# Patch stage of an eight-core vision tower: five unequal pieces, absolute features on ScalarE, one maximum on VectorE

**Trace summary.** The page is one execution under the profiler, slowest core; times in us unless marked ns, Lnnn a source line. Parts: engine busy times, 40 slices in busy tenths (PEclk is TensorE's granted clock), DMA queues, the critical chain, the costliest instruction groups (busy, mean ns, idle before and its releaser), DMA issues. The chain is left out here.

```text
span 376.3 us, 5941 instructions; the slowest of 8 cores (369.9 to 376.3 us)
## 1 busy us (share of the span) xinstructions
PE 303.5 (81%) x2379; PEld 170.9 (45%) x2379; DVE 208.8 (55%) x327; ACT 113.8 (30%) x248; POOL 92.5 (25%) x71
## 2 busy tenths in 40 slices
PE   1898777963885968787788999899999949699983
PEld 1764346741332433333357535444454514457552
DVE  5799987589999699999957321121221111011113
ACT  1100023589985757675502300100000000000012
POOL 1000333013679997566612000000000000000000
PEclk9999999695899899999999789999999987789999
DMA  7999400899998041300005999999999999999960
GB/s 185 295 336 242 92 0 2 250 307 326 345 345 311 1 170 82 127 0 0 0 0 180 316 326 329 344 347 337 347 336 343 344 343 301 341 340 335 347 243 24
DMA packets 12036, 86.89 MB, mean 231 GB/s; under 512 B 1580, under 2 KB 2332, under 8 KB 3368
## 3 DMA queue, kind: packets, MB, share of 16 engines
q1 hardware_dynamic: 11852, 86.39, 70.1%
q10 hardware_dynamic: 156, 0.11, 0.1%
HBM read 86.27 MB, written 0.22 MB: 230 GB/s over the span
## 5 line engine op out<-in xcount | busy, mean ns | idle before, releaser
L842 POOL TENSOR_TENSOR flow<-flow,c_row 128x864 f32<-128x864 f32 x31 | 62.4, 2015 | 31.2 <-DVE flow L964 30.7
L599 PE MATMUL psum<-flow,ident 128*128 128x432 f32 x128 | 57.2, 572 | 14.7 <-POOL flow L842 14.0
L964 DVE TENSOR_TENSOR_SCAN flow<-decay,psum 128x864 f32<-128x864 f32 x32 | 62.5, 1953 | 1.1
L1386 DVE TENSOR_TENSOR share<-psum,owner 128x288 f32<-128x288 f32 x16 | 7.3, 457 | 77.1 <-PE psum L1289 77.1
L762 ACT ACTIVATE decay<-dt,a_neg 128x280 f32<-128x280 f32 x96 | 43.5, 518 | 17.4 <-DVE flow L964 12.9
L1340 ACT ACTIVATE ys<-psum 128x192 f32<-128x192 f32 x16 | 5.3, 331 | 139.1 <-PE psum L1281 139.1
L599 PEld LDWEIGHTS psum<-flow,ident 128*128 128x128 f32 x128 | 22.7, 196 | 35.9 <-POOL flow L842 21.0
L950 DVE TENSOR_TENSOR psum<-dtu,psum 128x864 f32<-128x864 f32 x32 | 34.0, 1061 | 5.9 <-PE psum L579 2.9
L1235 PE MATMUL psum<-early_slots,xs 128*16 128x384 f32 x252 | 33.9, 521 | 0.4 <-PEq L1041 0.4
L1368 DVE COPY rows<-psum 128x384 f32<-128x384 f32 x16 | 8.9, 558 | 41.7 <-PE psum L1235 41.7
L1289 PE MATMUL psum<-ys,share 128*72 128x192 f32 x128 | 25.0, 340 | 7.2 <-ACT ys L1340 7.2
(11 more groups left out here) (221 smaller groups left out, 395.5 us busy)
## 6 DMA issues: line engine op xcount, KB each, us to landing
early_slots<-in_experts SPq DMA_DIRECT2D x42, 1152.0 KB, 29.2
late_slots<-in_experts SPq DMA_DIRECT2D x12, 1152.0 KB, 20.5
middle_slot<-in_experts SPq DMA_DIRECT2D x6, 1152.0 KB, 28.3
early_slots<-in_x_rest SPq DMA_DIRECT2D x4, 1512.0 KB, 20.1
w_slot<-in_experts SPq DMA_DIRECT2D x2, 1152.0 KB, 35.7
late_slots<-in_experts SPq DMA_DIRECT2D x2, 768.0 KB, 34.7
pack<-in_pack SPq DMA_DIRECT2D x1, 1201.5 KB
early_slots<-in_x_own SPq DMA_DIRECT2D x1, 864.0 KB, 8.4
```

What stands on the lines that cost most here:

```text
L599: last = nc.tensor.matmul(bank(mem, Y_BANK[d] + a, HALF), mem.ident, half(mem.flow[u % FLOWS], a), start=n == 0, stop=n == NS - 1)
L842: nc.gpsimd.tensor_tensor(chunks(mem.flow[u % FLOWS]), chunks(mem.flow[u % FLOWS]), mem.c_row[u % C_ROWS].unsqueeze(1).broadcast_to([128, ...
L964: nc.vector.tensor_tensor_scan(tile[:, order], mem.decay[u % DECAYS][:, order], in_psum()[:, order], 0.0, ALU.mult, ALU.add).then_inc(scan ...
```

**Starting point.**

| what | value |
|---|---|
| median of 3 runs | 376.09 us |
| profiled execution: its own time | 378.04 us |
| profiled execution: span of the slowest core (core 4), of all cores | 376.3 us, 369.9 to 376.3 us |
| busy over the span: TensorE, VectorE, ScalarE, GpSimd | 81%, 55%, 30%, 25% |
| 20 to 30 us: TensorE, VectorE, ScalarE busy; granted clock; DMA | 9.97, 9.86, 0.00 us; 1.00; 326 GB/s |
| 40 to 50 us: the same | 7.52, 10.00, 0.28 us; 1.00; 48 GB/s |
| 60 to 70 us: the same | 7.51, 5.18, 3.58 us; 0.77; 78 GB/s |
| 90 to 100 us: the same | 7.86, 9.58, 9.94 us; 0.69; 355 GB/s |
| TensorE, piece of 504: wide matmul (6 a part), narrow matmul (12 a part) | mean 382 ns; a group of 12 takes 0.84 us |
| ScalarE ACTIVATE 128x280 float32 (Mamba stage) | mean 518 ns |
| load of one piece of 504 tokens | 1,512 KB |

**Reference program.**

```python
def _L0_tok_ref(x, w, b):
    w_scale = jnp.max(jnp.abs(w), axis=(1, 2, 3), keepdims=True) / QMAX + 1e-12
    w_q = fake_quant(w, w_scale)
    y = jax.lax.conv_general_dilated(x, w_q, window_strides=(16, 16), padding='VALID', ...)
    y = y + b[None, :, None, None]
    ...
    a_scale = jnp.max(jnp.abs(y)) / QMAX + 1e-12      # one maximum over all images
    y = fake_quant(y, a_scale)
    return y
...
h = _L0_tok_ref(x, L0_tok_w, L0_tok_b)
h = _layernorm(h + _L0_attn_ref(h, ...))              # Mamba, both directions
h = _layernorm(h + _L0_ffn_ref(h, ...))               # 64 experts, soft routing
```

**Change tried.** The other tokens come in five pieces of 252, 504, 504, 504 and 252. ScalarE computes |scale * feature + bias| of each bank into a tile in SBUF, two instructions a piece; VectorE takes one maximum of each tile in place of a maximum and a minimum of each bank, and at the end one maximum of all of them. TensorE gets a bank back when ScalarE has read it. VectorE's program is now: split 0, split 1, split 2, own features, ends 1, split 3, ends 2, split 4, ends 3, split 5, ends 4, ends 5. ScalarE does these instructions ahead of the copies that follow the `mix` products. The loads, the splits and the matmuls cover the same tokens as before.

```diff
-PIECES = 5
-PIECE = (CORES - 1) * T // (PIECES - 1)
+PIECE_TOKENS = (T, 252, 504, 504, 504, 252)
+PIECES, PIECE = len(PIECE_TOKENS), max(PIECE_TOKENS)
...
+        def sizes(p):
+
+            tile = mem.f_size[p % 2]
+            return tile[:, 0:tokens(p)], tile[:, PIECE:PIECE + tokens(p) // 2]
...
                 for p in range(1, PIECES):
-                    sp.dma_start(mem.x[p], w["x_rest"][p - 1]).then_inc(x_loaded[p], 16)
+                    cols = slice(PIECE_AT[p] - PIECE_AT[1], PIECE_AT[p + 1] - PIECE_AT[1])
+                    sp.dma_start(mem.x[p], w["x_rest"][:, cols]).then_inc(x_loaded[p], 16)
...
+                act.wait_ge(row_loaded, 16 * len(rows))
+                for p in range(1, PIECES):
+                    act.wait_ge(acc_made, p + 1)
+                    if p > 2:
+                        act.wait_ge(reduced, 2 * (p - 2))
+                    for k, (of, to) in enumerate(zip(features(p), sizes(p))):
+                        step = nc.scalar.activation(to, of, ACT.Abs, bias=mem.tok_ab[:, k:k + 1], scale=mem.wq_scale[:, k:k + 1])
+                        step.then_inc(sized, 1)
                 act.wait_ge(w_loaded, 16 * len(loads))
...
                 def ends(p):
 
-                    ve.wait_ge(acc_made, p + 1)
-                    for k, tile in enumerate(features(p)):
-                        chain.add(nc.vector.tensor_reduce(mem.f_max[:, k, p - 1:p], tile, AX.X, ALU.max))
-                        last = nc.vector.tensor_reduce(mem.f_min[:, k, p - 1:p], tile, AX.X, ALU.min)
-                        if k == 0:
-                            chain.add(last)
-                    last.then_inc(acc_used, 1)
+                    for k, tile in enumerate(sizes(p)):
+                        ve.wait_ge(sized, 2 * (p - 1) + k + 1)
+                        nc.vector.tensor_reduce(mem.f_max[:, k, p - 1:p], tile, AX.X, ALU.max).then_inc(reduced, 1)
...
                 for p in range(PIECES):
                     split(p)
-                    if p == 1:
+                    if p == 2:
                         own_features()
                     if p > 1:
                         ends(p - 1)
                 ends(PIECES - 1)
-                ve.wait_ge(chain.sem, chain.n)
-                ve.wait_ge(acc_used, PIECES - 1)
-                chain.add(nc.vector.tensor_reduce(mem.ends[:, 0, :], mem.f_max, AX.X, ALU.max))
-                chain.settle(ve, nc.vector.tensor_reduce(mem.ends[:, 1, :], mem.f_min, AX.X, ALU.min))
-                for k in range(2):
-                    at = chain.add(nc.vector.tensor_scalar(mem.ends[:, :, k], mem.ends[:, :, k], mem.wq_scale[:, k:k + 1],
-                                                           mem.tok_ab[:, k:k + 1], ALU.mult, ALU.add))
-                ve.wait_ge(chain.sem, at)
-                chain.settle(ve, nc.vector.tensor_reduce(mem.one_max, mem.ends.rearrange("p a b -> p (a b)"), AX.X, ALU.max,
-                                                         apply_absolute_value=True))
+                ve.wait_ge(reduced, 2 * (PIECES - 1))
+                chain.settle(ve, nc.vector.tensor_reduce(mem.one_max, mem.f_max.rearrange("p a b -> p (a b)"), AX.X, ALU.max))
...
                     if p > 3:
 
-                        pe.wait_ge(acc_used, p - 3)
+                        pe.wait_ge(sized, 2 * (p - 3))
```

More of the change, by code:

```diff
@@ L23 @@
 KC = PIXELS // 128
-PIECES = 5
-PIECE = (CORES - 1) * T // (PIECES - 1)
+PIECE_TOKENS = (T, 252, 504, 504, 504, 252)
+PIECES, PIECE = len(PIECE_TOKENS), max(PIECE_TOKENS)
+PIECE_AT = [KC * sum(PIECE_TOKENS[:p]) for p in range(PIECES + 1)]
+assert PIECE_AT[-1] == CORES * KC * T
 REST_RING = 3
@@ L167, in patch_stage @@
     with ExitStack() as stack:
-        (w_loaded, row_loaded, ident_steps, prep, turned_w, kept_w, ws_made, ws_kept, rest_made, low_made, acc_made, acc_used, own_used, chain_sem, spread, top, quantised, var_ready, std_ready, normed, cols_made,
+        (w_loaded, row_loaded, ident_steps, prep, turned_w, kept_w, ws_made, ws_kept, rest_made, low_made, acc_made, sized, reduced, own_used, chain_sem, spread, top, quantised, var_ready, std_ready, normed, cols_made,
          cols_kept, mixed, mix_kept, squared, phi_sums, phi_root, a_exp) = semaphores(
@@ L171, in patch_stage @@
                 "w_loaded row_loaded ident prep turned_w kept_w ws_made ws_kept rest_made low_made "
-                "acc_made acc_used own_used chain spread top quantised var std normed cols_made "
+                "acc_made sized reduced own_used chain spread top quantised var std normed cols_made "
                 "cols_kept mixed mix_kept squared phi_sums phi_root a_exp").split()))
@@ L181, in patch_stage @@
         NARROW = D - WIDE
-        HALF_PIECE = PIECE // 2
-        def tokens(p):
-            return T if p == 0 else PIECE
+        tokens = PIECE_TOKENS.__getitem__
         def chunk_cols(p, half=None):
@@ L211, in features @@
             at = 2 + 2 * ((p - 1) % 3)
-            return bank(mem, at, PIECE), bank(mem, at + 1, HALF_PIECE)
+            return bank(mem, at, tokens(p)), bank(mem, at + 1, tokens(p) // 2)
+        def sizes(p):
+            tile = mem.f_size[p % 2]
+            return tile[:, 0:tokens(p)], tile[:, PIECE:PIECE + tokens(p) // 2]
         with nc.Block() as block:
@@ L414, in other_tokens @@
                             last = nc.tensor.matmul(narrow[h * NARROW:(h + 1) * NARROW], mem.tok_wT[:, kc, WIDE:D],
-                                                    x[:, kc, h * HALF_PIECE:(h + 1) * HALF_PIECE], start=kind == 0 and kc == 0,
+                                                    x[:, kc, h * tokens(p) // 2:(h + 1) * tokens(p) // 2], start=kind == 0 and kc == 0,
                                                     stop=kind == 2 and kc == KC - 1)
@@ L1418, in build @@
         x = early[:, EARLY * PAIR_COLS - X_COLS:]
-        buffers["x"] = [x[:, 0:KC * T]] + [x[:, KC * (T + p * PIECE):KC * (T + (p + 1) * PIECE)] for p in range(PIECES - 1)]
+        buffers["x"] = [x[:, PIECE_AT[p]:PIECE_AT[p + 1]] for p in range(PIECES)]
         size = KC * PIECE
@@ L1423, in build @@
         lows = early[:, REST_RING * size:REST_RING * size + X_COLS // 2].bitcast(BF16)
-        buffers["x_low"] = [lows[:, 0:KC * T]] + [lows[:, KC * (T + p * PIECE):KC * (T + (p + 1) * PIECE)] for p in range(PIECES - 1)]
+        buffers["x_low"] = [lows[:, PIECE_AT[p]:PIECE_AT[p + 1]] for p in range(PIECES)]
         assert REST_RING * size + X_COLS // 2 <= EARLY * PAIR_COLS - X_COLS
@@ L1444, in build @@
                 "tok_raw": [128, 2, PIXELS], "packout": [DH, sum(PACKOUT.values())], "ones": [128, 128], "tok_ab": [128, 2],
-                "wq_max": [128, 2], "wq_scale": [128, 2], "wq_inv": [128, 2], "f_max": [128, 2, PIECES - 1], "f_min": [128, 2, PIECES - 1],
-                "ends": [128, 2, 2], "one_max": [128, 1], "own_peak": [BLK, 1], "top_max": [1, 1], "q_scale": [BLK, 1], "q_inv": [BLK, 1],
+                "wq_max": [128, 2], "wq_scale": [128, 2], "wq_inv": [128, 2], "f_max": [128, 2, PIECES - 1], "f_size0": [128, 3 * PIECE // 2],
+                "f_size1": [128, 3 * PIECE // 2], "one_max": [128, 1], "own_peak": [BLK, 1], "top_max": [1, 1], "q_scale": [BLK, 1], "q_inv": [BLK, 1],
                 "ws_row": [BLK, D], "b_row": [BLK, D], "h": [BLK, NBLK, D], "hn": [BLK, NBLK, D], "proj_bias": [BLK, D],
@@ L1455, in build @@
             allocate(nc, during, buffers, {"split0": [SPLIT, T], "split1": [SPLIT, T]}, BF16)
-        for x, n in (("u", 2), ("decay", DECAYS), ("flow", FLOWS), ("dt", 2), ("dtu", 2), ("gate", 2), ("c_row", C_ROWS), ("split", 2)):
+        for x, n in (("u", 2), ("decay", DECAYS), ("flow", FLOWS), ("dt", 2), ("dtu", 2), ("gate", 2), ("f_size", 2), ("c_row", C_ROWS), ("split", 2)):
             buffers[x] = [buffers[f"{x}{i}"] for i in range(n)]
@@ L1548, in patches @@
     def patches(core):
-        others = np.concatenate([x[:core], x[core + 1:]]).reshape(PIECES - 1, PIECE, KC, 128)
-        return {"in_x_own": np.ascontiguousarray(piece(x[core])), "in_x_rest": np.stack([piece(v) for v in others])}
+        others = np.concatenate([x[:core], x[core + 1:]]).reshape(-1, KC, 128)
+        cuts = np.cumsum(PIECE_TOKENS[1:-1])
+        return {"in_x_own": np.ascontiguousarray(piece(x[core])), "in_x_rest": np.concatenate([piece(v) for v in np.split(others, cuts)], axis=1)}
     nc = bacc.Bacc("TRN2", target_bir_lowering=False, num_devices=CORES, dynamic_dma_scratch_size=1024)
@@ L1554 @@
     w |= {name: nc.dram_tensor("in_" + name, shape, F32, kind="ExternalInput").ap()
-          for name, shape in (("x_own", (128, KC * T)), ("x_rest", (PIECES - 1, 128, KC * PIECE)))}
+          for name, shape in (("x_own", (128, KC * T)), ("x_rest", (128, PIECE_AT[-1] - PIECE_AT[1])))}
     out = nc.dram_tensor("out", (NBLK, BLK, D), F32, kind="ExternalOutput").ap()
```

**Predicted.** The prediction took VectorE to bound the patch stage. Load 1.1, reductions 0.8 less 0.2, TensorE 0.5 to 0.9 and tail 0.8 made about 3.0 us, passed through in full: 373.1 us, range 371.2 to 375.2.

**Outcome.** Faster: a run takes 0.96% less time than it did.

The changed kernel took 371.79 us (median of 4 runs, 371.68 to 372.91) beside 375.85 us for the kernel before (4 runs, 374.73 to 376.71): a ratio of 0.9904, 95% interval 0.9876 to 0.9931 (the two medians alone, 4.06 us apart, give 0.9892). Timed once more with other kernels the ratio was 0.9927 (0.9904 to 0.9951). The first is a gain of 3.6 us of 376, the second of 2.7, and 2.6 to 3.6 us lies in both intervals. Runs in which the cores of one die showed a clearly lower granted clock than the others are left out of every ratio here.

What follows compares the result with a forecast made beforehand.

Steps and rivals of the forecast that it cites:

- VectorE bounds the stage: Patch stage: VectorE is busy almost without a gap until the last split at 50.1 us; everything later hangs on its end.
- The wait for the load of the first piece: Start of the patch stage: VectorE's 2.40 us wait goes, the second piece lands about 1.3 us after split 1; gain 1.1 us.
- The reductions: VectorE ahead of the last split: two of every four go, 3.4 us becomes about 2.6; gain 0.8, less 0.2 for splits.
- TensorE behind the last split: From last split to last matmul: 2.3 us becomes about 1.4 for 252 tokens, TensorE itself the limit; gain 0.5 to 0.9.
- The tail from the last matmul to the transpose: End of the patch stage: 3.2 us becomes about 2.4, as the mix products end later than the maximum; gain 0.8 us.
- Together: At the transpose: the gains of load, reductions, last matmul and tail make about 3.0 us.
- the gain passes through in full: Mamba stage and expert loads: both start or continue that much sooner, so the whole gain reaches the end, 373.1 us.
- the road to the slower side: Start of the Mamba stage: granted clock at half speed some 5 us more, giving 378 us; slower by over 0.5%: chance 0.07.
- ScalarE's new work is free: Patch stage: ScalarE was idle there, so its new work costs no time.

**Why the prediction was right, and where its steps missed.**

The prediction was 373.1 us, and the changed kernel took 371.79. The mechanism was right. Several terms were mis-sized: the gain inside the patch stage was put a quarter too low, and its way to the end was taken as free of loss. These two errors offset each other in part, so that the number came out this close is partly luck. The main cause of the gain is that VectorE, which limits the stage that finds the global maximum, comes to that maximum about 4 us sooner: TensorE's transpose of the maxima, its first step that needs all of them, starts at 51.1 us on the mean of the eight cores in place of 55.1.

In the list, a piece is a group of the other cores' tokens, a split is VectorE's subtractions that cut a piece's pixels into bf16 parts, and the own features are those of the core's own 288 tokens.

- That VectorE bounds the stage, and that all later work hangs on its end: right. With four maxima whose results nobody uses put in front of the last one on VectorE, the transpose moved back to 54.9 us and the kernel took 0.9983 of the time before (0.9962 to 1.0003), no gain clear of the noise. With TensorE kept busy during that delay it took 1.0004.
- The wait for the load of the first piece, predicted as 2.40 us falling to a wait of 1.3 for the second: right. VectorE waited 1.17 us there on the slowest core, and over all cores its load waits fell from 1.86 to 0.81 us on the mean.
- The reductions, predicted as a gain of 0.8 us less 0.2 for more split instructions: too small, and the largest miss at the transpose. I took the slot of a full piece as 1.7 us; between the splits it was 1.83 us. After the change the three sets ahead of the last split take 0.51, 0.90 and 0.91 us, 2.3 in place of the 2.6 that I had. So they give 1.3 us, and the halves cost 0.3 (8 instructions of 0.86 us in place of 4 of 1.65 for the same tokens): 1.0 us net in place of 0.6.
- TensorE behind the last split, predicted as 0.5 to 0.9 us less: right, 2.27 us became 1.64.
- The tail from the last matmul to the transpose, predicted as 3.2 us becoming 2.4 with the three `mix` products, TensorE's next work, as the new limit: the limit is right, the gain a little off. It became 2.15, a gain of 1.1 in place of 0.8, and the maximum was ready half a microsecond before TensorE came to it.
- Together I had about 3.0 us at the transpose, where my terms sum to 3.0 to 3.4; it was 4.1 on the slowest cores and 4.0 on the mean.
- Which part carries it: with the new reductions alone, the four equal pieces kept, the kernel took 0.9945 of the time before and the transpose came 2.6 us sooner; with the unequal pieces alone it took 0.9959 and 1.1 us sooner. The ratios are 2.1 and 1.6 us with wide intervals, but the mean over the eight cores and all runs of the time from first to last instruction fell by 2.3 and 1.05 us, beside 3.4 with the whole change. VectorE's fewer reductions, the shorter end included, are thus about two thirds of the gain, and the pieces one third. The place of the own features is a part of the latter: with them behind the first piece of the others the transpose came 1.6 to 1.8 us later, because VectorE then waits for TensorE's own products (2.40 us on one core).
- That the gain passes through in full: wrong by about a sixth. The Mamba stage started 4.35 us sooner on the mean, but the first expert load behind it only 3.6 us, 193.7 in place of 197.3. So 0.8 us was lost in between. That time goes with TensorE's granted clock, which is the road to the slower side that I had named at some 5 us. In the kernel before, five of eight cores had a fall of the clock between the transpose and the Mamba stage, where for three of the five it cost nothing, and the other three had one in the first ten microseconds of that stage. In the changed kernel none had a fall of note ahead of it, and four had one in its first ten microseconds. Up to that expert load those four took 133.8 us on the mean, the others 132.0; so one core more with an early fall is worth only 0.2 us (an estimate: an eighth of the difference). The rest is that either group took longer than before the change, where it had been 133.4 and 131.4 us. From 70 to 100 us the granted clock of the cores without the early fall was 0.66 on three cores and 0.72 on one, where it had been 0.77 on four of the five before; the fifth had 0.66 as well and took 132.1 us. These go together, but no run changed that later clock by itself, so it is not shown as the cause.

This is core 3 of the changed kernel beside core 0 of the same execution. A window has its length in us, then busy us and instructions of TensorE, its weight loads, VectorE, ScalarE and GpSimd, then granted clock, DMA share and GB/s:

```profile
60.00:70.00 10.00, 9.25 (x26) 6.88 (x27) 4.58 (x10) 5.40 (x10) 0.24 (x3) 0.66 0.85 292
```

```profile
60.00:70.00 10.00, 8.62 (x34) 6.21 (x35) 6.65 (x16) 6.96 (x14) 0.24 (x3) 1.00 0.84 262
```

Core 3 got through 26 matmuls at a clock of 0.66, core 0 through 34 at 1.00. From the start of the Mamba stage to its first late load core 3 needed 133.65 us and core 0 131.95. The four cores with the early fall needed 133.7 to 133.9 us, the other four 131.6 to 132.3; in the kernel before it was 133.0 to 134.1 us for three cores and 131.1 to 132.1 for five. The later window on core 0, before the change and after it:

```profile
70.00:100.00 30.00, 20.67 (x66) 11.14 (x65) 28.02 (x34) 27.27 (x55) 9.64 (x7) 0.77 1.00 324
```

```profile
70.00:100.00 30.00, 22.68 (x58) 11.61 (x58) 27.57 (x26) 27.58 (x56) 12.62 (x9) 0.66 1.00 333
```

That ScalarE's new work is free holds as well: it had been idle, and the table that it had loaded at 0.73 us served the absolute value and the exponential, with the next load at 52.12 us, for the square root. The Trainium skill has this in "ScalarE: Activation LUTs", section "Table sets: the hidden batching unit": cheap functions, the absolute value among them, are in every set. The trace agrees.

The maxima from SBUF were no quicker than those from PSUM had been: 504 columns 667 ns beside 675, 252 columns 404 beside 408. So the gain of the reductions is their number, not the memory that they read. By the Trainium skill, "VectorE: DVE Perf Modes", section "The perf-mode tier table", a reduction runs at the lowest rate from either memory. The trace agrees.

**What to carry to other kernels.**

Where one engine paces a stage, give the work that needs only a read of its inputs to an idle engine in a form that halves what is left for the first one: one |ax + b| on ScalarE turned a maximum and a minimum into one maximum. Make the first and the last piece of such a pipeline small, the first because its load isn't covered and the last because everything behind it isn't, and place side work where its own input is surely ready. Look where the granted clock falls, on every core, before counting a gain as passed through: a fall that sat in slack can move into a stretch that TensorE limits. And where the slowest core's time is noisy, compare the mean span of all cores too: here it put two kernels 0.8 us apart, with a standard error of 0.3, that the ratios left unresolved.

**What the runs showed of the hardware that was not expected.**

The fall of the granted clock behind the transpose goes with how long TensorE had just waited, and differs from core to core within one execution. In the kernel before, TensorE waited 1.08 us for the maximum after a stretch with shorter waits, and on core 0 the clock was 0.52 at 56 to 60 us:

```profile
55.32 0.27 PE L440 MATMUL psum<-ident,one_max 128*1 128x128 f32 x1 [1.08 <-DVE one_max L344]
...
56.88 4.15 PE L378 MATMUL psum<-packout 96*128 96x192 f32 x12
```

```profile
56.00:60.00 4.00, 4.00 (x16) 3.98 (x17) 3.50 (x13) 0.77 (x3) 1.40 (x1) 0.52 0.02 4
60.00:64.00 4.00, 4.00 (x24) 3.91 (x23) 2.64 (x12) 0.54 (x3) 1.89 (x2) 0.62 0.00 0
```

The 12 `mix` matmuls took 4.15 us there and 2.21 on core 4, which had waited 1.07 us and kept 1.00. Cores 0 and 3 so started the Mamba stage 11.2 us behind the transpose and the others 9.7. In all, five of eight cores fell there. With the changed pieces but the old reductions the wait was 0.65 us, and four of eight fell. In the changed kernel, which has no wait there, the lowest mean between the transpose and the Mamba stage was 0.96. With VectorE delayed by four maxima with unused results the wait was 3.35 us, and all eight fell (10.4 to 11.7 us from the transpose to the Mamba stage). With 2.8 us of transposes with unused results in that wait, 0.73 us were left, two of eight had a lower clock in that stretch, 0.82 on the mean of it, and none started later. The Trainium skill describes this in "TensorE: Matmul & The Clock Gate", section "What's actually happening": the clock passes half of its pulses after idleness and all of them after activity. The rows agree in the two levels.

What stays open is why the same wait lets the clock fall on some cores and not on others. Keeping TensorE busy at the start of the Mamba stage itself was not tried.
